# Softmax, ELU and a normalisation worked in place in PSUM, with one DMA for the destination rows, doubled q and k, and new orders of work

### What is the reference?

```python
def mha(x, Wq, bq, Wk, bk, Wv, bv, Wf, bf, adj):        # 6 heads of 64
    q, k, v = heads(x @ Wq + bq), heads(x @ Wk + bk), heads(x @ Wv + bv)
    scores = q @ k.T / np.sqrt(64)
    probs = softmax(scores + where(adj, 0.0, -9e15))
    return merge(probs @ v) @ Wf + bf

def gat(x, adj, W, b, w_src, w_dst, H_w, H_b):          # 12 heads of 32
    h = einsum('bnd,ade->bane', x, W)
    th = tanh(h)
    attn = th @ w_src + (th @ w_dst).T                  # 128x128 for each head
    attn = where(attn >= 0, attn, 0.2 * attn)
    attn = softmax(where(~adj, -999.0, attn))
    out = elu(merge(attn @ h + b))
    gate = sigmoid(x @ H_w.T + H_b)
    return gate * out + (1.0 - gate) * x

x = layernorm(x + mha(x, *L0, adj)); x = layernorm(x + gat(x, adj, *L1))
x = layernorm(x + mha(x, *L2, adj)); x = layernorm(x + gat(x, adj, *L3))
```

### What does the change do?

- The leaky slope, the mask and the maximum of the second softmax work in the logits' own PSUM bank; the exponential reads the bank and writes `L`, of which there is now one buffer instead of two (`mG`, `lG` and `rG` keep two).
- The division, the exponential and the ELU after `o_back`, and the residual sum, statistics and normalisation after `out_proj`, read and write their PSUM bank; the tile `o` is gone. The small tiles of both normalisations have two buffers.
- The banks of `logits`, `o_back` and `out_proj` are therefore given back later: see the table `read`. `load_x` may start after the residual sum (`d_y0`) rather than after the normalisation (`d_y`).
- The pieces of the source and destination terms lie side by side, so that one DMA for each unit replaces three. The matmul of `src_dst` has 72 rows instead of 96.
- The first three weights are loaded by DMAs that ScalarE issues, and there are three staging tiles instead of two; the other loads at the start are reordered.
- `qT` and `kT` hold two pairs of units instead of one.
- All five lists of steps are new. The blank groups go from 79 to 87: before the first projection from 40 to 27, with five more right after it; the others stand in the body and, above all, around the last units.

```diff
-NX, NXT, NXS, NVA, NC, NY, NYT, NHA, NGATE, NO, NTAIL, NSD, NL, NPG = 4, 4, 2, 3, 1, 4, 1, 3, 3, 2, 3, 2, 2, 2
-WSLOTS, NSTAGE, BANKS = 8, 2, 6
+NX, NXT, NXS, NQ, NVA, NC, NY, NYT, NHA, NGATE, NTAIL, NSD, NL, NG, NPG = 4, 4, 2, 2, 3, 1, 4, 1, 3, 3, 3, 2, 1, 2, 2
+WSLOTS, NSTAGE, BANKS = 8, 3, 6
 
 PE_STEPS = """
...
-warm@23:0 warm@24:0 warm@25:0 warm@26:0 warm@27:0 warm@28:0 warm@29:0 warm@30:0 warm@31:0 warm@32:0 warm@33:0
-warm@34:0 warm@35:0 warm@36:0 warm@37:0 warm@38:0 warm@39:0 q_T_01@1:0 qk_T_2@1:1 k_T_01@1:2 q_T_01@3:3 scores@0
...
+warm@23:0 warm@24:0 warm@25:0 warm@26:0 q_T_01@1:0 warm@27:1 warm@28:1 warm@29:1 warm@30:1 warm@31:1 k_T_01@1:1
+qk_T_2@1:2 k_T_01@3:3 scores@0 v_proj@0:4 q_T_01@3:5 qk_T_2@3:0 probs_T1@0 v_proj@1:1 probs_T0@0 v_proj@2:2
+context@0:3 scores@1 v_proj@3:4 out_proj@0:5 warm@32:0 warm@33:0 warm@34:0 warm@35:0 warm@36:0 warm@37:0 warm@38:0
...
 ACT_STEPS = """
-weight_high@0 weight_high@1 x_T_high@0 x_T_high@1 q_out_01@1 x_T_high@2 x_T_high@3 qk_out_2@1 k_out_01@1 att_exp0@0
...
+first_weight@0 first_weight@1 first_weight@2 weight_high@0 x_T_high@0 x_T_high@1 weight_high@1 q_out_01@1 x_T_high@2
...
 SP_STEPS = """
-weight@0 weight@1 bias_columns@0 load_adj@0 head_selectors@0 load_x@0 load_x_T@0 load_x_T@1 constants@0 bias_rows@0
-bias_rows@1 load_x_T@2 load_x_T@3 load_x@1 load_x@2 load_x@3 bias_rows@2 weight@2 weight@3 load_x_T@4 load_x_T@5
...
+bias_rows@1 load_x@1 load_x@2 load_x@3 weight@4 head_selectors@0 weight@5 load_x_T@4 load_x_T@5 load_x@4 load_x_T@6
+load_x_T@7 load_x_T@8 load_x_T@9 load_x@5 dst_rows@0 load_x_T@10 load_x@6 dst_rows@1 load_x_T@11 store@0 load_x@7
...
-            sel[32 * g + a, a] = 1.0
+            sel[GH * g + a, a] = 1.0
...
-        qT, kT = sb("qT", [128, KT, 2, 128]), sb("kT", [128, KT, 2, 128])
+        qT, kT = sb("qT", [128, NQ, KT, 2, 128]), sb("kT", [128, NQ, KT, 2, 128])
...
-        st, mv, ve, rs = sb("st", [128, 6]), sb("mv", [128, 2]), sb("ve", [128, 1]), sb("rs", [128, 1])
+        st, mv, ve, rs = (sb(n, [128, 2, w]) for n, w in (("st", 6), ("mv", 2), ("ve", 1), ("rs", 1)))
...
-        pieces = sb("pieces", [128, 96], bf16)
+        pieces = sb("pieces", [128, 2, 3, GH], bf16)
...
-        mG, lG, rG = (sb(n, [128, NL, GH]) for n in ("mG", "lG", "rG"))
+        mG, lG, rG = (sb(n, [128, NG, GH]) for n in ("mG", "lG", "rG"))
...
-        o = sb("o", [128, NO, D])
...
         read = {"x_T": d_xTl, "q_T_01": a_q01, "k_T_01": a_k01, "qk_T_2": a_qk2, "v_proj": d_v, "context": d_cTl,
-                "out_proj": d_y0, "y_T": d_yTl, "h_proj": d_h, "gate_proj": d_gb, "src_dst": d_sd,
-                "weighted_T": a_oT, "o_back": d_o,
-                "logits0": a_w[0], "logits1": a_w[1], "logits2": a_w[2],
+                "out_proj": d_y, "y_T": d_yTl, "h_proj": d_h, "gate_proj": d_gb, "src_dst": d_sd,
+                "weighted_T": a_oT, "o_back": d_od,
+                "logits0": a_eG[1], "logits1": a_eG[3], "logits2": a_eG[5],
                 "gat_probs_T0": a_ptG[0], "gat_probs_T1": a_ptG[1], "gat_probs_T2": a_ptG[2]}
         bank, freed, last = {}, {}, {}
...
             def load_x(v):
                 if v >= NX:
-                    sp.wait_ge(d_y, v - NX + 1)
+                    sp.wait_ge(d_y0, v - NX + 1)
...
             def weight(c):
-                i, n = c // 6, c % 6
-                A_, G_ = f"L{2 * i}_gnn_", f"L{2 * i + 1}_gnn_"
-                w = (A_ + "Wq", A_ + "Wk", A_ + "Wv", A_ + "Wf", G_ + "W", G_ + "H_w")[n]
-                if c >= NSTAGE:
-                    sp.wait_ge(d_wl, c - NSTAGE + 1)
-                dma(staged[c % NSTAGE][:, :, :], I[w]).then_inc(s_slot[c % NSTAGE], 16)
+                sp.wait_ge(d_wl, c - NSTAGE + 1)
+                dma(staged[c % NSTAGE][:, :, :], weight_source(c)).then_inc(s_slot[c % NSTAGE], 16)
...
                 sp.wait_ge(d_sd, v + 1)
                 if v < NSD:
                     sp.wait_ge(d_sel, 1)
-                for g in range(3):
-                    dma(sel[96 + g:97 + g, v % NSD, :].rearrange("g (a m) -> g a m", a=GH),
-                        sd[32 * g + GH:32 * g + 2 * GH, v % NSD, :]).then_inc(s_flat[v % NSD], 16)
+                dma(sel[96:99, v % NSD, :].rearrange("g (a m) -> g a m", a=GH),
+                    sd[3 * GH:6 * GH, v % NSD, :]).then_inc(s_flat[v % NSD], 16)
...
-                mm(bank["src_dst", v][0:96, 0:128], pieces[:, :], identb[:, :], start=True, stop=True).then_inc(p_sd, 1)
+                mm(bank["src_dst", v][0:6 * GH, 0:128], pieces[:, :, :, :].rearrange("p s g a -> p (s g a)"), identb[:, :], start=True, stop=True).then_inc(p_sd, 1)
...
-                pe.wait_ge(s_flat[v % NSD], 48 * (v // NSD + 1))
+                pe.wait_ge(s_flat[v % NSD], 16 * (v // NSD + 1))
...
+            def first_weight(c):
+
+                act.dma_start(staged[c][:, :, :], weight_source(c)).then_inc(s_slot[c], 16)
+
...
-                if v > 1:
-                    act.wait_ge(p_s, v - 1)
+                if v >= 2 * NQ:
+                    act.wait_ge(p_s, v - 2 * NQ + 1)
                 for f in range(2):
-                    done = av(qT[:, f, :, :], pairs(bank["q_T_01", v][:, f * 256:(f + 1) * 256]), ACT.Identity,
+                    done = av(qT[:, v // 2 % NQ, f, :, :], pairs(bank["q_T_01", v][:, f * 256:(f + 1) * 256]), ACT.Identity,
                               bias=bq[:, half(v), f:f + 1], scale=DH ** -0.5)
                 done.then_inc(a_q01, 2)
...
             def leaky(v, t):
                 act.wait_ge(p_z[t], v + 1)
+                z_ = bank[f"logits{t}", v][:, :]
+                av(z_, z_, ACT.Prelu, alpha=0.2).then_inc(a_w[t], 1)
+
+            def gat_exp(v, c):
+                t = c // 2
+                act.wait_ge(d_mG[t], v + 1)
                 if v >= NL:
                     act.wait_ge(p_ptG[t], v - NL + 1)
-                av(L[:, v % NL, GB * t:GB * t + GB, :], four(bank[f"logits{t}", v][:, :]), ACT.Prelu,
-                   alpha=0.2).then_inc(a_w[t], 1)
-
-            def gat_exp(v, c):
-                act.wait_ge(d_mG[c // 2], v + 1)
-                if v >= NL:
-                    act.wait_ge(d_rG, v - NL + 1)
-                for a in range(2 * c, 2 * c + 2):
-                    l_ = L[:, v % NL, a, :]
-                    done = av(l_, l_, ACT.Exp, bias=mG[:, v % NL, a:a + 1],
-                              accum_out=lG[:, v % NL, a:a + 1])
+                if v >= NG:
+                    act.wait_ge(d_rG, v - NG + 1)
+                for i in range(2 * (c % 2), 2 * (c % 2) + 2):
+                    a = GB * t + i
+                    done = av(L[:, v % NL, a, :], bank[f"logits{t}", v][:, i * 128:(i + 1) * 128], ACT.Exp,
+                              bias=mG[:, v % NG, a:a + 1], accum_out=lG[:, v % NG, a:a + 1])
                 done.then_inc(a_eG[c], 1)
...
-                av(tail[:, v % NTAIL, :], o[:, v % NO, :], ACT.Exp, bias=minus[:, :]).then_inc(a_e, 1)
+                av(tail[:, v % NTAIL, :], bank["o_back", v][:, 0:D], ACT.Exp, bias=minus[:, :]).then_inc(a_e, 1)
...
-                x_ = x[:, v % NX, :]
-                vec.tensor_tensor(x_, bank["out_proj", v][:, 0:D], x_, ALU.add).then_inc(d_y0, 1)
+                s_ = bank["out_proj", v][:, 0:D]
+                vec.tensor_tensor(s_, s_, x[:, v % NX, :], ALU.add).then_inc(d_y0, 1)
...
             def att_stats(v):
                 dve.wait_ge(d_y0, v + 1)
-                vec.bn_stats(st[:, :], x[:, v % NX, :]).then_inc(d_st, 1)
+                vec.bn_stats(st[:, v % 2, :], bank["out_proj", v][:, 0:D]).then_inc(d_st, 1)
 
             def att_mean_var(v):
                 dve.wait_ge(d_st, v + 1)
-                if v > 0:
-                    dve.wait_ge(d_y, v)
-                vec.bn_aggr(mv[:, :], st[:, :]).then_inc(d_mv, 1)
+                if v > 1:
+                    dve.wait_ge(d_y, v - 1)
+                vec.bn_aggr(mv[:, v % 2, :], st[:, v % 2, :]).then_inc(d_mv, 1)
...
-                vec.tensor_scalar(y[:, v % NY, :], x[:, v % NX, :], mv[:, 0:1], rs[:, :], ALU.subtract, ALU.mult).then_inc(d_y, 1)
+                vec.tensor_scalar(y[:, v % NY, :], bank["out_proj", v][:, 0:D], mv[:, v % 2, 0:1], rs[:, v % 2, :], ALU.subtract, ALU.mult).then_inc(d_y, 1)
...
-                vec.copy_predicated(L[:, v % NL, GB * t:GB * t + GB, :],
+                vec.copy_predicated(four(bank[f"logits{t}", v][:, :]),
                                     nota[:, v % GRAPHS, :].unsqueeze(1).to_broadcast([128, GB, 128]),
                                     masked[:, :].unsqueeze(1).to_broadcast([128, GB, 128])).then_inc(d_pred[t], 1)
...
             def gat_max(v, t):
                 dve.wait_ge(d_pred[t], v + 1)
-                vec.tensor_reduce(mG[:, v % NL, GB * t:GB * t + GB], L[:, v % NL, GB * t:GB * t + GB, :], AX.X, ALU.max,
+                if v >= NG:
+                    for c in (2 * t, 2 * t + 1):
+                        dve.wait_ge(a_eG[c], v - NG + 1)
```

(114 more changed lines are left out.)

592 lines of the change are left out of this document (265 added, 327 removed).

### What did one profiled run look like?

How to read it: one execution, slowest core, us unless ns; L and a number is a source line. 1 busy time by engine, 2 the same in 40 slices (tenths; PEclk the granted TensorE clock), 3 DMA queues, 4 the chain that set the end, 5 groups by cost and what they waited for, 6 DMA issues and landing times.

```text
span 599.7 us, 15193 instructions; the slowest of 8 cores (595.8 to 599.7 us)
## 1 busy us (share of the span) xinstructions
PE 560.3 (93%) x4955; PEld 492.9 (82%) x4955; DVE 466.2 (78%) x890; ACT 485.4 (81%) x1741; POOL 318.9 (53%) x486
## 2 busy tenths in 40 slices
PE   8899999999999998999999999999999999899873
PEld 8888888878889887888788878888998888888762
DVE  3357688887677887989986967897787978798784
ACT  3285699899887997998998887899859996887892
POOL 0334456563755547565645546673674547446444
PEclk9899999999999999999999999999999999999998
DMA  8726010011110012000000010100101010000001
GB/s 209 238 92 208 19 42 28 16 41 28 54 56 15 16 28 94 28 28 29 28 28 15 16 41 16 42 28 2 41 29 28 2 42 28 15 1 16 16 4 52
DMA packets 16605, 26.42 MB, mean 44 GB/s; under 512 B 4112, under 2 KB 14608, under 8 KB 16528
## 3 DMA queue, kind: packets, MB, share of 16 engines
q1 hardware_dynamic: 16528, 25.45, 13.7%
HBM read 18.85 MB, written 6.29 MB: 42 GB/s over the span
## 4 chain that ended last, share of the span: by engine, by line
PE 45%; DVE 18%; issue 11%; POOL 9%; ACT 7%; DMA 7%; SPq 4%; DVEq 0%; POOLq 0%; ACTq 0%
PE W L585 6%; PE W L587 5%; PE W L586 5%; DMA sel<-sd 5%; PE W L745 4%; SPq L553 4%; DVE L L1057 3%; PE W L576 3%; PE S L665 3%; PE W L577 3%; PE W L578 3%; PE W L735 3%; ACT L L888 2%; DVE mG L1063 2%; ACT pT L841 2%
## 5 line engine op out<-in xcount | busy, mean ns | idle before, releaser
L888 ACT ACTIVATE L<-L,mG 128x128 f32<-128x128 f32 x384 | 150.6, 409 | 3.4 <-DVE mG L1063 3.2
L1145 POOL TENSOR_TENSOR pT<-pT,rT 128x384 f32<-128x384 f32 x64 | 57.6, 912 | 56.4 <-DVE rT L986 56.4
L1057 DVE COPY_PREDICATED_SCALAR L<-nota,masked 128x512 f32 x96 | 73.1, 789 | 12.6 <-ACT L L879 12.4
L1161 POOL TENSOR_TENSOR hw<-th,rows 128x768 f32<-128x768 f32 x32 | 61.1, 1908 | 39.1 <-ACT th L873 37.3
L888 ACT ACTIVATION_READ_ACCUMULATOR L<-L,mG 128x1 f32 x384 | 79.8, 208 | 0.0
L841 ACT ACTIVATE pT<-S,mT 128x128 f32<-128x128 f32 x192 | 68.3, 382 | 6.4 <-DVE mT L981 6.1
L879 ACT ACTIVATE L<-W 128x512 f32<-128x512 f32 x96 | 53.3, 603 | 17.4 <-PE W L735 17.0
L1063 DVE TENSOR_REDUCE mG<-L 128x4 f32<-128x512 f32 x96 | 63.0, 674 | 0.2
L745 PE MATMUL W<-ident,L 128*128 128x128 f32 x384 | 56.1, 276 | 4.0 <-issue 2.3
L896 ACT ACTIVATE ptG<-W 128x512 f32<-128x512 f32 x96 | 56.5, 606 | 3.6 <-PE W L745 3.6
L745 PEld LDWEIGHTS W<-ident,L 128*128 128x128 f32 x384 | 43.2, 141 | 10.1 <-issue 4.7
(11 more groups left out here) (166 smaller groups left out, 1905.2 us busy)
## 6 DMA issues: line engine op xcount, KB each, us to landing
x<-in_x SPq DMA_DIRECT2D x16, 192.0 KB, 2.5
mid<-tail SPq DMA_DIRECT2D x16, 192.0 KB, 2.0
x<-mid SPq DMA_DIRECT2D x16, 192.0 KB, 2.4
out<-tail SPq DMA_DIRECT2D x16, 192.0 KB, 1.9
xT<-in_xT SPq DMA_DIRECT2D x13, 192.0 KB, 3.6
sel<-sd SPq DMA_DIRECT2D x96, 3.0 KB
ws<-in_L_gnn_Wq SPq DMA_DIRECT2D x2, 576.0 KB, 4.3
ws<-in_L_gnn_Wk SPq DMA_DIRECT2D x2, 576.0 KB, 6.7
```

Source lines behind the costliest of these rows:

```text
L888: done = av(l_, l_, ACT.Exp, bias=mG[:, v % NL, a:a + 1], accum_out=lG[:, v % NL, a:a + 1])
L1057: vec.copy_predicated(L[:, v % NL, GB * t:GB * t + GB, :], nota[:, v % GRAPHS, :].unsqueeze(1).to_broadcast([128, GB, 128]), masked[:, :]. ...
L1145: g.tensor_tensor(p_, p_, bc(rT[:, 3 * b:3 * b + 3], 128), ALU.mult).then_inc(g_pn[b], 1)
L1161: g.tensor_tensor(hw[:, :, :], th[:, :].unsqueeze(1).to_broadcast([128, 2, D]), wsd[:, half(v), :].rearrange("p (s n) -> p s n", s=2), ALU ...
```

### How long did it take before?

| | before |
|---|---|
| median of 3 runs | 602.18 us (599.85 to 603.13) |
| time of the profiled execution | 601.48 us |
| its span on the slowest core (core 6) | 599.7 us |
| spans of the 8 cores | 595.8 to 599.7 us |
| TensorE (PE) busy | 560.3 us |
| ScalarE (ACT) busy | 485.4 us |
| VectorE (DVE) busy | 466.2 us |
| GpSimd (POOL) busy | 318.9 us |

### What did the forecast say?

The prediction took TensorE, busy for 560.3 of 599.7 us, as the bound, with only idle time to win. Its terms summed as 602.2 - 8 - 3 - 2 - 1 + 3 = 591 us, range 580 to 603 us.

### Did it help?

New time over old: 0.9839, so faster.

| | before | after |
|---|---|---|
| median | 602.65 us (599.85 to 603.67, 4 runs) | 592.58 us (590.75 to 593.17, 4 runs) |
| ratio to before | | 0.9839, 95% interval 0.981 to 0.9869 |
| spans of the 8 cores, profiled execution | 595.8 to 599.7 us | 586.4 to 591.4 us |
| TensorE busy / idle, slowest core | 560.3 / 39.4 us | 559.7 / 31.7 us |

The kernel is faster by 10.1 us, or 1.6%. In a later comparison it took 593.25 us beside 601.05 us (ratio 0.9848, interval 0.9807 to 0.989), so the result repeats. Some executions of these kernels are slow, with the cores of a die at a lower granted clock; all times in this document are medians of the others.

The account below looks back on a forecast made before the run.

Parts of the forecast that it names:

- The single DMA: Destination rows ahead of the logits' matmul: one DMA removes two issues, about 1.46 us, from each wait; 11 us in all.
- waits in the body: TensorE's logits' matmul waits for the destination rows, 11.5 us in 18 waits: nearly all should go, counted as 8 us.
- the drained end: Last three units, with nothing to hide behind: 1.46 us off the chain each time, 3 to 4 us, counted as 3.
- The start: The 3.3 us wait before the first projection shrinks with the first weights issued at once from ScalarE: 2 us.
- ScalarE's shorter exponentials: Second softmax: exponentials reading PSUM save 27 ns each, 10 us less on ScalarE, which isn't the bound; counted as 1 us.
- Banks held longer: PSUM banks of the logits and two further stages: TensorE will sometimes wait for one of six; 3 us back.
- The strongest case against the forecast: Held PSUM banks cost TensorE 0.5 us for half of 96 logits banks, 24 us against 14 gained: about 612 us; slower 0.14.
- The terms beside the DMA: Start, ScalarE's exponentials and longer held PSUM banks, counted as 2 us and 1 us gained against 3 us back.

### Why the forecast time held, and which of its terms did not

The forecast was 591 us, from 602.2 us, in a range of 580 to 603 us. The kernel after took 592.58 us. The gain had been summed from five terms; they are taken one by one.

**The single DMA is the cause of the gain: right, in mechanism and about right in size.** The forecast was 8 us from waits in the body and 3 us from the drained end, 11 us in all. With the single DMA and its layout alone in the old kernel the time fell from 603.20 to 590.11 us, by 13.1 us, and in a second comparison from 601.05 to 591.19 us, by 9.9 us. With three DMAs put back into the new kernel it rose from 592.58 to 608.38 us. TensorE had waited 11.5 us for the destination rows in the kernel before, 8.4 us of it in the body and 3.1 us around the last three units, as the forecast had split it (though three times two issues are 4.4 us, not the 3 to 4 us that it wrote). In the kernel after, that wait is no longer in the list of its waits. The mechanism is that SyncE issued three DMAs one after another, each issue at some 0.72 us, and the logits' matmul could start only after the third. One issue for all 36 rows took the same 0.72 us. A unit near the end reached its logits 2.25 us after the first issue instead of 3.35 us. The Trainium skill, page "DMA: Bandwidth & Descriptors", section "Rules for kernel authors", says to merge many small transfers into one large one, since small ones pay mostly overhead; this trace agrees, with 0.72 us per issue whether the DMA moves 12 rows or 36.

**The start was to give 2 us: right in size, for another reason.** The forecast was that the 3.3 us wait ahead of the first projection shrinks because ScalarE issues the first weights at once. On the slowest core the first projection began at 10.41 us instead of 17.19 us, and on all eight at 10.3 to 11.8 us instead of 13.5 to 17.2 us. The first score matmul followed at 25.9 us instead of 27.8 us; the median of the eight cores went from 24.2 to 22.6 us. But the weights did not come sooner: ScalarE began to work on the first one at 6.87 us, before at 5.59 us, and on the second at 11.23 us, before at 10.71 us. What had held the first projection up was the order of VectorE's steps. The chain of the kernel before (start us, us, what):

```profile
11.91 1.36 DVE w1l L963
13.27 1.21 DVE nota L957 x2
14.47 1.73 DVE sel L946 x2
16.20 0.94 DVE xTl L969 x2
```

The low part of x, which the projection needs, stood in VectorE's list behind the second weight, the mask and the selectors. In the new list it comes right after the first weight, at 9.34 us, and the selectors at 37 us. The 3.3 us wait is still there, now ahead of the second projection:

```profile
2.09 12.80 DMA ident<-in_c_ident
14.92 0.23 DVE identb L940
16.03 1.37 DVE w1l L970
```

The low part of the second weight stands behind VectorE's copy of the identity, whose load landed only at 14.9 us. Whether the 1.6 to 1.9 us of the start reach the end of the kernel, no run with the start alone shows.

**ScalarE's shorter exponentials were to give 1 us: missed.** The forecast took 27 ns off each exponential for reading PSUM. It went from 409 to 393 ns, 12.0 us less in all, but the reads of its accumulator went from 79.8 to 89.3 us, so that 2.5 us are left. Within the new orders even that is gone: 226.4 us for both from SBUF, 227.9 us from PSUM. ScalarE's busy time fell by 7.8 us, from 485.4 to 477.6 us. With softmax and ELU back in SBUF in the new orders the kernel took 604.21 us, so these orders lean for 11.6 us on work in place or on what goes with it. None of it shows against the old kernel, which without it and with the single DMA took 590.11 us.

**Banks held longer were to cost 3 us: not found as a wait.** The seven largest waits of TensorE after hold none for a bank of the logits; the one wait on the step that gives back the bank of `o_back` is 0.7 us. The price may have gone into the new orders instead, which were made for banks that are given back later; no run separates that. The strongest case against the forecast, 0.5 us for half of the 96 banks or 24 us in all, did not come about.

**The terms beside the DMA were to sum to nothing, -2 - 1 + 3 = 0: near it, by luck.** With a single DMA on both sides, the kernel after took 592.58 us against 590.11 us, and 593.25 us against 591.19 us. That is 2.1 to 2.5 us in disfavour of the rest, which the intervals don't settle. With three DMAs on both sides it is settled: 608.38 us against 603.20 us, a ratio of 1.0092 (1.0061 to 1.0124). The new orders leave the three DMAs less time; TensorE waits 20.5 us for the rows there, against 11.5 us in the old orders. The forecast gave the orders no term of their own, and they move several microseconds both ways. On the slowest cores, with the single DMA alone in the old kernel the score matmuls ran from 24.9 to 527.5 us and the span ended at 587.8 us; in the kernel after they ran from 25.9 to 539.5 us and it ended at 591.4 us. So the new orders take 11.0 us more from the first scores to the last, and 8.4 us less behind them; in part that is work moved from the end into the body. Part of the 11.0 us are blank matmuls: 6.0 us of them lie between 30 and 530 us, 0.7 us in the old orders. Which of the new orders, the doubled q and k, the reordered start and the work in place costs something was not separated.

### What carries over to other kernels?

When several small DMAs from one queue feed one consumer, read the duration of an issue and multiply: the consumer waits for the last issue, and merging them, here by laying 36 rows side by side at the cost of one changed layout, gave at least as much as the whole change with all its rescheduling. When a change comes as a bundle, run the cheapest part alone: the bundle gave 7.8 to 10.1 us, that part 9.9 to 13.1 us. When an engine waits for an operand, look at what stands ahead of that operand's step in the list of the engine that makes it, before moving the load. And a new order of steps is fitted to the resources that it was made for: taking one away later (three DMAs, or SBUF tiles instead of PSUM) cost this one 12 to 16 us, which tells of the fit and not of a gain.

### What did the runs show of the hardware?

An issue on SyncE's queue does not cost by bytes. The one of the 9 KB DMA of destination rows took 0.72 us, that of a 192 KB store 0.34 us (both in the lines of the kernel after above), and the 3 KB ones 0.72 us at the median.

Some ELU steps on VectorE took up to four times their usual length. In the old kernel with the single DMA, the first of the two took 517 ns at the least, 559 ns at the median and 2202 ns at the most. One long case of the second, in the timeline (start us, us, engine, instruction):

```profile
497.56 0.54 DVE L1087 SCALAR_TENSOR_TENSOR o<-tail,o 128x384 f32<-128x384 f32 x1
497.77 2.02 POOL L1163 TENSOR_TENSOR hw<-th,rows 128x768 f32<-128x768 f32 x1 [0.82 <-ACT th L872]
498.14 2.07 DVE L1092 SCALAR_TENSOR_TENSOR tail<-o,y 128x384 f32<-128x384 f32 x1
```

With both inputs in SBUF, the step began while a GpSimd product over 768 columns ran (497.77 to 499.79 us) and ended 0.42 us behind it, as if it had started only when GpSimd ended. All 16 of the 64 ELU steps that took over 0.7 us there began while a GpSimd instruction ran. Another 15 began so and stayed short: 11 beside GpSimd steps of at most 24 columns, 4 in the last 0.3 us of a wide one. With one of the inputs in PSUM, in the kernel after, the same two steps never took more than 564 and 558 ns:

```profile
L1096 DVE SCALAR_TENSOR_TENSOR W<-tail,W x32: 544/554/564, 81.0 to 583.4; 128x384 f32<-128x384 f32 x32
```

```profile
L1101 DVE SCALAR_TENSOR_TENSOR tail<-W,y x32: 540/549/558, 82.2 to 584.0; 128x384 f32<-128x384 f32 x32
```

The Trainium skill, page "SBUF — State Buffer", section "SBUF: two separate sides", describes a port pair that VectorE and GpSimd share as an exclusive lock, which a VectorE instruction with two SBUF inputs takes against a GpSimd instruction that reads SBUF. The trace agrees: 2.07 us beside GpSimd's product, 558 ns at most once one input is in PSUM, though 30 of the 64 steps began beside a GpSimd instruction there too. With the ELU put back into SBUF in the new orders, the two steps took up to 1546 and 1730 ns again. The two steps took 44.3 us of VectorE in the kernel before and 35.4 us after, on an engine that does not bound this kernel.

The start differs from core to core within one execution. In the kernel before and in the kernel after the core with the longest wait at the start, 3.3 us, was also the slowest of all; in the repeat of the single DMA it was the core with a wait of 4.5 us. In the new kernel with three DMAs it was not so: its slowest core was among those whose scores began early, at 22.1 us. The clock adds to such a wait. In the kernel before, TensorE was idle for 3.3 us until 17.19 us; its granted clock was 1.00 until 18 us, 0.50 from 18.2 to 21.3 us (the lower of its two levels, 1.2 GHz), and 1.00 from 21.6 us on. In the repeat, after 4.5 us of idle time, it was 0.50 from 19 to 24 us. Differences of 2 us between kernels are of the size of this effect.
